# Four edits to a fused two-layer kernel: two Wo tiles inside the last attention units, five weight splits at the end of the gate stage, one code tile decoded earlier, the root table loaded first

## The chip, the cores and the metric

The kernel runs on one core of a Trainium2 chip. The metric is the device time of one execution in microseconds (us). TensorE (PE) multiplies, VectorE (DVE) and ScalarE (ACT) work on tiles, GpSimd (POOL) does almost nothing here, and SyncE (SP) issues nearly all transfers.

## The reference

The input x is 1024 tokens (2 x 512) of 512 numbers. Four blocks follow, each as `x = x + layernorm(block(layernorm(x)))`:

- A: weights stored as 4-bit codes (16 fixed levels, one scale per 64 inputs) with low-rank additions. `attn = (q + k + v) / 3` of three linear maps, `x1 = x + o(attn)`, then `x1 + down(silu(gate(x1)) * up(x1))` with 1792 inner columns.
- B: `x @ W_base + b` plus 8 low-rank experts whose weights are the sparsemax of router logits.
- C: causal attention with 32 query heads of 16 numbers, one shared key and value head and a linear position bias, then Wo.
- D: 8 experts `relu(x @ W_e + b_e)`, of which the two with the largest gate logits are averaged.

## The kernel before

All arithmetic that matters is done as pairs of 16-bit halves: a matrix is split into a high half (rounded to f16) and a low half (the rest), and a product is three TensorE passes, high x high, high x low, low x high (`product`). For a weight, `piece_high(i)` on ScalarE makes the high half from a staged f32 copy and `piece_low(i)` on VectorE the low half (through the helper `low`, L884); each of the 9 such weights is a *piece* with its own stage buffer, and the semaphore `piece` counts finished low halves. The engines follow programs written out by hand, in fixed order; every wait is a semaphore.

**The start (block A, decode).** The codes come in 29 tiles of 128 x 1024, two at a time. Each tile n is decoded by `warp(n)` on VectorE (L900, L902), six `line` activations (a parametric ReLU) on ScalarE (L649) and `scaled(n)` on VectorE (L914). Time in this stage is counted in quarters qq, in which each engine does a fixed list. Tiles 0 to 3 are q and k, tiles 4 and 5 are v; for v, `add_lora`, `w_high` (ScalarE) and `w_low` (VectorE, L919) follow, and then TensorE begins the first product with `first_half` (L1331). Between these lie the statistics of x (`x_moments`, L932/934), whose variances ScalarE turns into roots (`x_deviation`, L675) and VectorE into normalised tiles (`x_norm`). x comes in two loads of 1 MB; the second (tiles 4 to 7) is queued behind codes 4 and 5. ScalarE's functions need a table in place: the first line loads one (0.74 us), the first root another (21.63 us) that serves the lines as well, the gate's silu a third.

**The gate stage and the mixture (blocks A and B).** Products of gate and up run until about 261 us, then down and the mixture run in 10 steps of the loop over `STEPS_B`: TensorE's products for one token tile of down, the norms in between (`moments`, `residual`, `ln_in` on VectorE, `deviation` on ScalarE), the router and base products of the tile before. Base, router, the low-rank factors and the bias (pieces 0 to 3) are staged apart and split when the gate stage is over; q, k, v, wo and gate (pieces 4 to 8) share one 8 KB buffer `STAGE`, so each is loaded when the one before it is split, in the steps 0, 2, 3 and 4 (`piece_at`). x is read again from memory before the first step, since its buffer held other data.

**The attention (block C).** It runs in 40 *units* (query tile, half of the heads, key tile): scores, an exponential on ScalarE, `weigh` (the product with V, L1577), and when a group of units ends, VectorE copies the one PV bank (`sums`, L1154), TensorE transposes it (`turn`) and VectorE divides (`divide`). The row maximum of each query tile must be in the row 6 of `QX` before the tile's first unit: VectorE reduces, TensorE transposes, ScalarE negates, and SyncE copies it out to memory and back (`minus_max_rows`, L508 and L512); TensorE waits for it (`m_in`) at the tile's first unit, for the last tile unit 32. The eight expert matrices (1 MB each) pass through two stage buffers; `split_expert(e)` on VectorE (L1031 and L884) makes both halves, at the units in `split_at`; the load of expert e + 2 waits for the split of expert e. SyncE issues experts 0 and 1 ahead of the rows 2 to 7, the others behind row 7.

**The tail (Wo and block D).** A loop of 11 steps; in step s: transposes of attention tile s (`aT`), transposes of the normalised tile s - 2 (`TD`), the 8 expert products of tile s - 3, the gate product `z` of tile s - 2 and the Wo product `w` of tile s. All results pass through one ring of 8 PSUM banks in this order. Before the first step TensorE waits until every attention bank is free. VectorE and ScalarE follow: high and low half of aT, statistics and residual of C (`moments`, `residual`), the norm for D, the gate's ranking, the biased expert outputs. Experts 6 and 7 are split in step 2.

## Time and profile before

| | us |
|---|---|
| median of 3 runs (lowest, highest) | 826.84 (825.53, 827.97) |
| the profiled execution's own time | 826.98 |
| its span (first to last instruction) | 825.2 |
| busy: PE, DVE, ACT | 737.3 (89%), 612.3 (74%), 416.8 (51%) |
| chain that ended last: PE, DVE, ACT, issue, DMA | 72%, 15%, 7%, 3%, 2% |

The page's picture of the span, 40 slices of 20.6 us, a digit being tenths of a slice in which the engine was busy:

```profile
PE   0369999999999799899779899999978999999996
...
DVE  6997989999975367654678676667868877776666
ACT  6998999999984211211101454554742323223222
...
PEclk9979999999999899999869999999999999999999
```

PEclk is the granted clock of TensorE in tenths of full speed. The chain is followed back from the last instruction: at each step to what released it, or to the instruction before it on its engine. A timeline row gives start, duration, engine, line, operation, operands and count; in brackets stands how long the engine had been idle and who released it.

### The profile page before, as it was taken

The page shows a single profiled execution, that of the slowest core. Times are in us where ns is not written, and L with a number is a line of the kernel's source. Part 1 is how long each engine was busy: PE and PEld are TensorE (multiplying, and loading weights), DVE is VectorE, ACT ScalarE, POOL GpSimd, SP SyncE. Part 2 cuts the span into 40 slices and gives each one's busy share as a digit, 9 for nine tenths or more (in the row PEclk, how much of TensorE's full clock was granted, in tenths as well). Part 3 has the DMA queues.
Part 4 walks back from the last instruction along what each step waited for, and adds up shares of the span by engine and source line. Part 5 has one row for each costly group of instructions (what it writes and reads, how often), then busy time and mean ns, then how long its engine had stood idle before and what let it go on. Part 6 is the DMA issues. An engine that isn't in the chain of part 4 may idle for free.

```text
span 825.2 us, 10538 instructions
## 1 busy us (share of the span) xinstructions
PE 737.3 (89%) x4046; PEld 347.5 (42%) x4046; DVE 612.3 (74%) x1072; ACT 416.8 (51%) x571; POOL 6.0 (1%) x18
## 2 busy tenths in 40 slices
PE   0369999999999799899779899999978999999996
PEld 0234444444444355454545335333223444444442
DVE  6997989999975367654678676667868877776666
ACT  6998999999984211211101454554742323223222
POOL 0200000000000000000000000000000000000000
PEclk9979999999999899999869999999999999999999
DMA  9941212312502201207022902000250000000000
GB/s 327 263 133 67 88 64 76 103 52 73 153 29 105 101 2 51 29 15 140 5 27 51 211 2 104 2 2 1 103 204 1 2 14 13 14 1 14 14 14 25
DMA packets 22938, 55.59 MB, mean 67 GB/s; under 512 B 4313, under 2 KB 11801, under 8 KB 20617
## 3 DMA queue, kind: packets, MB, share of 16 engines
q1 hardware_dynamic: 22312, 51.89, 21.5%
q0 software_dynamic: 576, 3.03, 1.4%
q8 instruction: 32, 0.52, 0.3%
q14 instruction: 18, 0.14, 0.1%
HBM read 49.38 MB, written 5.54 MB: 67 GB/s over the span
## 4 chain that ended last, share of the span: by engine, by line
PE 72%; DVE 15%; ACT 7%; issue 3%; DMA 2%; SPq 0%; DVEq 0%; ACTq 0%
PE psum L1285 41%; PE psum L1495 7%; ACT arena L649 4%; PE psum L1454 4%; PE psum L1577 4%; PE psum L1417 3%; DVE arena L1088 3%; DVE arena L884 3%; PE psum L1562 2%; ACT arena L635 2%; PE psum L1537 2%; PE psum L1276 2%; PE psum L1455 1%; DMA arena<-in_w_q 1%; DVE arena L1154 1%
## 5 line engine op out<-in xcount | busy, mean ns | idle before, releaser
L1285 PE MATMUL psum<-arena 128*128 128x512 f16 (+3 forms) x1984 | 386.2, 353 | 5.9 <-DVE arena L884 5.8
L1285 PEld LDWEIGHTS psum<-arena 128*128 128x128 f16 x1984 | 178.7, 98 | 209.6 <-issue 6.5
L649 ACT ACTIVATE arena<-arena 128x1024 f32<-128x1024 f32 x174 | 171.2, 1059 | 5.8 <-DVE arena L902 5.7
L1088 DVE TENSOR_REDUCE arena<-psum 128x1 f32<-128x512 f32 (+3 forms) x176 | 107.7, 638 | 42.0 <-PE psum L1455 40.4
L804 ACT ACTIVATE arena<-psum 128x1024 f32<-128x1024 f32 x80 | 80.6, 1023 | 68.3 <-PE psum L1564 35.9
L635 ACT ACTIVATE arena<-psum 128x512 f16<-128x512 f32 (+1 forms) x74 | 39.7, 567 | 104.9 <-PE psum L1417 47.6
L833 ACT ACTIVATE arena<-arena 128x512 f32<-128x512 f32 x64 | 45.6, 721 | 89.3 <-DVE arena L1214 89.2
L1454 PE MATMUL psum<-arena 80*128 80x128 f16 (+3 forms) x256 | 72.5, 323 | 10.0 <-DVE arena L1088 7.9
L884 DVE SCALAR_TENSOR_TENSOR arena<-psum,arena 128x512 f16<-128x512 f32 (+1 forms) x74 | 45.6, 642 | 47.5 <-ACT arena L635 47.5
L1495 PE MATMUL psum<-arena 128*128 128x512 f16 (+1 forms) x370 | 75.8, 357 | 0.0
L1214 DVE SCALAR_TENSOR_TENSOR arena<-psum,arena 128x512 f32<-128x512 f32 x64 | 43.6, 689 | 38.9 <-PE psum L1285 37.5
L1276 PE MATMUL psum<-arena 128*128 128x128 f32 x160 | 26.1, 315 | 45.5 <-DVE arena L944 31.0
L635 ACT ACTIVATE arena<-arena 128x512 f16<-128x512 f32 (+6 forms) x63 | 52.8, 871 | 21.2 <-DVE arena L1015 8.5
L1562 PE MATMUL psum<-arena 80*128 80x512 f16 x160 | 58.2, 384 | 2.5 <-DVE arena L1088 2.1
L632 ACT ACTIVATE arena<-arena 128x1 f32<-128x1 f32 x56 | 11.4, 203 | 84.5 <-DVE arena L849 84.5
L1455 PE MATMUL psum<-arena 128*128 128x128 bf16 x256 | 54.0, 235 | 0.0
L1495 PEld LDWEIGHTS psum<-arena 128*128 128x128 f16 x370 | 34.1, 99 | 34.3 <-issue 2.2
L1276 PEld LDWEIGHTS psum<-arena 128*128 128x128 f32 x160 | 22.4, 165 | 50.5 <-issue 32.3
L1577 PE MATMUL psum<-arena 128*32 128x512 f32 x320 | 42.6, 604 | 0.8 <-DVE arena L1154 0.4
L1454 PEld LDWEIGHTS psum<-arena 80*128 80x128 f16 x256 | 26.5, 104 | 37.8 <-DVE arena L1088 26.0
L1223 DVE TENSOR_TENSOR arena<-arena 128x512 f32<-128x512 f32 x56 | 38.3, 684 | 2.0 <-ACT arena L833 2.0
L900 DVE SCALAR_TENSOR_TENSOR arena<-arena 128x1024 f32<-128x1024 int32 x29 | 35.3, 1218 | 4.7 <-DMA arena<-in_codes_attn 4.7
(101 smaller groups left out, 660.3 us busy)
## 6 DMA issues: line engine op xcount, KB each, us to landing
arena<-in_w_e SPq DMA_DIRECT2D x8, 1024.0 KB, 4.8
arena<-in_codes_gu SPq DMA_DIRECT2D x14, 512.0 KB, 4.9
arena<-in_codes_attn SPq DMA_DIRECT2D x8, 512.0 KB, 11.0
arena<-in_x SPq DMA_DIRECT2D x4, 1024.0 KB, 7.4
arena<-q_half SPq DMA_DIRECT2D x32, 128.0 KB, 4.4
arena<-in_codes_down SPq DMA_DIRECT2D x7, 512.0 KB, 4.7
arena<-in_scales_down SPq DMA_DIRECT2D x14, 256.0 KB
q_half<-arena SPq DMA_DIRECT2D x16, 128.0 KB, 2.0
```

Source lines behind the costliest of these rows:

```text
L635: nc.scalar.activation(dst, src, ACT.Copy, scale=scale).then_inc(sig, 1)
L649: nc.scalar.activation(WB[n % 8], WB[n % 8], ACT.Prelu, bias=bias, scale=scale, alpha=slope).then_inc(S("line"), 1)
L804: nc.scalar.activation(PT4[:, u % 2, 2 * half:2 * half + 2, :], ring_sc.at(key), ACT.Exp).then_inc(ring_sc.free(key), 1)
L884: V.scalar_tensor_tensor(out=dst, in0=src, scalar=scale, in1=hi, op0=ALU.mult, op1=ALU.subtract).then_inc(sig, 1)
L1088: V.tensor_reduce(MX[:, tt, h:h + g], ring.at(key)[:, 0:g * w].rearrange("p (g w) -> p g w", g=g), AX_X, ALU.max).then_inc(ring.free(key), 1)
L1276: ins = nc.tensor.transpose(ring.at(key)[:, P * k:P * k + P], src[:, P * k:P * k + P], IDF)
L1285: ins = mm(dst, l, r, start=(i == 0), stop=(i == len(pairs) - 1))
L1454: mm(dst, QX[0:QROWS, h + i, P * tt:P * tt + P], KX[0:QROWS, 512 * b:512 * b + w], start=True, stop=True)
L1455: ins = mm(dst[:, w - P:w], IDB, MASKQ, start=False, stop=True, skip_group_check=True)
L1495: ins = mm(*parts[i], start=(i == 0), stop=(i == len(parts) - 1), skip_group_check=True)
L1562: ins = mm(dst, KX[0:QROWS, keys], QX[0:QROWS, h:h + 4, tile], start=True, stop=not ends_here)
L1577: ins = mm(ring_pv.at(key)[32 * g:32 * g + 32, :], V1[:, 4 * (tt // 4) + j, :], PT4[:, u % 2, g, :], start=(j == 0), stop=ends(u), skip_gr ...
```

## The change

- *Root table.* ScalarE takes one root of a zero before its first line, so the table that serves roots and lines is loaded at the start. Another root, of no use otherwise, is taken at the end of the gate stage.
- *v's codes.* `warp(4)` moves from qq 5 to qq 3, ahead of the statistics of tiles 4 to 7, and `scaled(0)` and `scaled(1)` from qq 4 to just behind it.
- *Weights.* The pieces are renumbered: q, k, v, wo and gate first, then base, router, factors and bias. The five have stage buffers of their own (in the code buffers and in the room of `b_e`), which SyncE loads together when the last `w_low` is done; they share one semaphore count. They are split in qq 63 to 66, behind the last gate product's work, and ahead of base. The mixture's steps hold no piece any more; TensorE's first router product waits for all nine.
- *Wo.* Transposes of attention tiles 0 and 1 at unit 35, their Wo products at units 37 and 39, in a ring of two banks of their own; their halves on ScalarE at unit 35, on VectorE at unit 36; the statistics of tile 0 at unit 39. Tile 2's transposes go behind the last unit, ahead of the last `turn`, then TD of tile 0, the Wo product of tile 2 and z of tile 0, and the loop begins at step 3. In it TD comes behind the first two expert products. D's normalised tiles and the biased expert outputs have other buffers.
- *Experts.* `split_at` moves two units ahead, and expert 2's load goes in front of `minus_max_rows(7)`; experts 6 and 7 are split behind the first gate ranking.

The diff, cut to its core:

```diff
+        XN_D = grid(152 * K, 2, D)
...
+        STAGE_EARLY = [at(140 * K, KC * D), BEB[:, 0:KC * P], BEB[:, KC * P:KC * P + KC * HD], at(132 * K, KC * D),
+                       BEB[:, KC * P + KC * HD:KC * P + KC * HD + KC * NE]]
...
+        LEAD = 2
+        LEAD_AT = NU - 5
...
+        ring_lead = Ring(S, "lead", banks(0, 2), [(kind, t) for kind in ("aT", "w") for t in range(LEAD)])
...
-        ring_tail = Ring(S, "tail", banks(0, 8), tail)
+        ring_tail = Ring(S, "tail", banks(2, 6) + banks(0, 2), tail)
...
-        piece_at = {0: [4], 2: [5], 3: [6], 4: [7, 8]}
-        split_at = {30: [0], 32: [1], 34: [2], 35: [3], 37: [4], 38: [5]}
+        N_EARLY = 5
+        early_piece_at = {63: [0], 64: [1, 2], 65: [3], 66: [4]}
+        split_at = {28: [0], 30: [1], 32: [2], 33: [3], 35: [4], 36: [5]}
...
             ring_main.wait_full(sp, ("u", 9, HF - 1))
-            load_piece(0)
+            load_piece(N_EARLY)
+            sp.wait_ge(S("w_low"), N_HU - 4)
+            for i in range(N_EARLY):
+                load_piece(i)
             ring_main.wait_full(sp, ("u", OC - 1, HF - 1))
-            for i in range(1, N_FIRST):
+            for i in range(N_EARLY + 1, NW):
                 load_piece(i)
...
                 for tt in range(2, TT):
+                    if tt == TT - 1:
+                        load_piece(NW + 2)
                     minus_max_rows(tt)
...
+            act.wait_ge(S("cum_zero"), 1)
+            nc.scalar.activation(SD["D", "x"][:, 0, :], CUM[:, 0, 0:1], ACT.Sqrt).then_inc(S("table"), 1)
+            act.wait_ge(S("table"), 1)
...
+                for i in early_piece_at.get(qq, []):
+                    piece_high(i)
...
-                if q == 0:
+                if q == 0 and p != 1:
                     for n in duo(p - 1):
                         scaled(n)
...
-                if q in (1, 2):
+                if qq == 3:
+                    warp(4)
+                    for n in duo(0):
+                        scaled(n)
+                if q in (1, 2) and qq != 5:
                     for n in duo(p + 1)[q - 1:q]:
                         warp(n)
...
+            for u in range(NU + 2):
+                if u == LEAD_AT + 1:
+                    for t in range(LEAD):
+                        a_low(t)
...
+                if u == NU - 1:
+                    c_moments(0)
...
+            c_residual(0)
+            c_moments(1)
+            a_low(LEAD)
+            d_in(0)
+            c_residual(1)
+            divide(2 * TT - 1)
+            t_low("D", 0, ring_tail, ("TD", 0))
+            d_in(1)
+            gate(0)
+            split_expert(NE - 2)
+            split_expert(NE - 1)
+            for s in range(LEAD + 1, STEPS_D):
...
-                        pe.wait_ge(S("piece"), N_FIRST)
+                        pe.wait_ge(S("piece"), NW)
...
+                if u == LEAD_AT:
+                    ring_max.wait_all_free(pe)
+                    for t in range(LEAD):
+                        a_transposes(t)
+                if u == LEAD_AT + 2:
+                    out_product(0)
+                if u == LEAD_AT + 4:
+                    out_product(1)
+                if u == NU + 1:
+                    a_transposes(LEAD)
                 if 1 <= u <= NU:
                     weigh(u - 1)
                 if ends(u - 2):
                     turn(group(u - 2))
...
+            d_transposes(0)
+            out_product(LEAD)
+            gate_product(0)
...
+            for s in range(LEAD + 1, STEPS_D):
+                t = s - 3
                 if s < TT:
+                    a_transposes(s)
+                for e in range(2):
+                    expert(e, t)
+                if s - 2 < TT:
+                    d_transposes(s - 2)
+                for e in range(2, NE):
+                    expert(e, t)
+                if s - 2 < TT:
+                    gate_product(s - 2)
+                if s < TT:
+                    out_product(s)
```

## Rows read from the trace of the kernel before

**Rows 1.** Windows: us, busy of each engine (count), PE clock, DMA share, GB/s

```profile
261.00:264.00 3.00, 3.00 (x16) 1.37 (x14) 1.38 (x2) 2.16 (x2) 0.00 (x0) 1.00 0.60 196
...
264.00:268.00 4.00, 4.00 (x21) 1.78 (x19) 3.66 (x4) 1.97 (x4) 0.00 (x0) 1.00 0.98 367
...
281.90:286.70 4.80, 4.80 (x14) 2.29 (x15) 0.69 (x2) 0.60 (x1) 0.00 (x0) 0.53 0.00 0
...
609.60:632.10 22.50, 15.23 (x79) 7.61 (x77) 12.72 (x28) 4.70 (x10) 0.00 (x0) 0.85 0.16 57
...
626.60:815.00 188.40, 188.34 (x974) 89.42 (x975) 138.96 (x301) 54.91 (x95) 0.00 (x0) 0.99 0.03 11
```

**Rows 2.** Timeline, start of the program: start, us, engine, line, operation [idle, releaser]

```profile
21.63 1.28 ACT L675 ACT_TABLE_LOAD   x1
...
22.09 0.69 DVE L932 BATCH_NORM_STATS2 arena<-arena 128x6 f32<-128x512 f32 x1 [3.54 <-DMA arena<-in_x]
...
25.30 2.35 DVE L914 SCALAR_TENSOR_TENSOR arena<-arena 128x1024 f32<-128x1024 f32 x2
...
26.15 0.47 ACT L675 ACTIVATE arena<-arena 128x1 f32<-128x1 f32 x4
...
32.72 1.22 DVE L900 SCALAR_TENSOR_TENSOR arena<-arena 128x1024 f32<-128x1024 int32 x1
...
54.49 1.06 ACT L635 ACTIVATE arena<-arena 128x1024 f16<-128x1024 f32 x1 [0.59 <-DVE arena L961]
...
56.95 7.39 PE L1331 MATMUL psum<-arena 128*128 128x512 f16 x24 [7.38 <-DVE arena L919]
```

**Rows 3.** Timeline, from the last gate product to the mixture

```profile
256.55 1.22 DVE L919 TENSOR_TENSOR arena<-arena 128x1024 f16<-128x1024 f32 x1
...
264.31 4.24 DVE L884 SCALAR_TENSOR_TENSOR arena<-arena 128x2048 f16<-128x2048 f32 x4 [1.11 <-ACT arena L635]
...
273.59 1.91 ACT L635 ACTIVATE arena<-arena 128x2048 f16<-128x2048 f32 x1 [6.42 <-DMA arena<-in_w_q]
...
277.75 0.69 DVE L847 BATCH_NORM_STATS2 arena<-psum 128x6 f32<-128x512 f32 x1
...
281.89 1.11 PE L1276 MATMUL psum<-arena 128*128 128x128 f32 x4 [4.66 <-DVE arena L879]
```

**Rows 4.** Timeline, PE in the fourth mixture step

```profile
338.70 0.39 PE L1503 MATMUL psum<-arena 128*128 128x512 f16 x1 [2.45 <-DVE arena L884]
```

**Rows 5.** Timeline, from the last unit to the expert products

```profile
608.55 1.07 PE L1577 MATMUL psum<-arena 128*32 128x512 f32 x8 [0.31 <-ACT arena L804]
...
614.51 4.22 PE L1285 MATMUL psum<-arena 128*128 128x512 f16 x12 [1.42 <-DVE arena L884]
...
632.12 23.77 PE L1285 MATMUL psum<-arena 128*128 128x512 f16 x120
```

**Rows 6.** DMA issues: the expert loads by tile; the gate weight on the DMA view

```profile
DMA to landing us min/median/max: 4.7/4.8/10.0
...
arena<-in_w_gate SPq DMA_DIRECT2D x1, 16.0 KB, 1.8
```

**Rows 7.** Timeline, units 30 to 32

```profile
583.00 0.69 DVE L1154 COPY arena<-psum 128x512 f32<-128x512 f32 x1 [2.08 <-PE psum L1577]
...
584.85 2.29 DVE L884 SCALAR_TENSOR_TENSOR arena<-arena 128x2048 f16<-128x2048 f32 x1
...
588.45 1.04 PE L1562 MATMUL psum<-arena 80*128 80x512 f16 x4
```

**Rows 8.** Timeline, SyncE's DMA issues in the attention

```profile
463.24 0.91 SPq L503 DMA_DIRECT2D arena<-in_w_e  x2
...
465.74 0.34 SPq L508 DMA_DIRECT2D minus_max<-arena  x1
...
473.92 0.52 SPq L512 DMA_DIRECT2D arena<-minus_max  x1
...
583.70 0.31 SPq L508 DMA_DIRECT2D minus_max<-arena  x1
```

More of the change, by code:

```diff
@@ L1033, in split_expert @@
                 low(EW[e][1], w, WSCALE, EW[e][0], S("piece"))
-            for i in range(1, N_FIRST):
+            for i in range(N_EARLY, NW):
                 piece_low(i)
@@ L1136, in _ @@
                     row_maxima((s, i))
-                for i in piece_at.get(s, []):
-                    piece_low(i)
                 if has_a:
@@ new lines, in expert @@
+            def expert(e, t):
+                if t == 0:
+                    pe.wait_ge(S("piece"), NW + e + 1)
+                key = ("e", e, t)
+                ring_tail.wait_free(pe, key)
+                product(ring_tail.at(key), [halves(XT, k, slice(P * t, P * t + P)) for k in range(KC)],
+                        [halves(EW[e], k, slice(0, D)) for k in range(KC)]).then_inc(ring_tail.full(key), 1)
+            d_transposes(0)
+            out_product(LEAD)
+            gate_product(0)
```

159 lines of the change are left out of this document (82 added, 77 removed).

## The prediction

> **What bounds the kernel now.** (Times of the new kernel below are on today's time axis, each stage by itself.) I read the page's engine shares and chain of waits first, then a table of windows by stage, then the timelines where the windows show TensorE idle. TensorE is busy for 89% of the span and is 72% of the chain, so I look for its gaps and ask of each edit whether it shortens one. The expert products are the plain case: from 626.6 to 815.0 TensorE is busy 188.34 of 188.40 us [rows 1]; nothing there is to be had. Four gaps are touched by the change. At the start TensorE waits 7.4 us for v's weight and begins at 56.95 [rows 2]. Between the gate stage and the mixture it waits 4.66 us, and until 286.7 it then runs at a granted clock of 0.53 [rows 1, 3]. In the fourth mixture step it waits 2.45 us, behind the load and split of the gate weight [rows 4]. From the last attention product (end 609.6) to the first uninterrupted run of expert products (632.12) it is busy 15.23 of 22.5 us at clock 0.85 [rows 1, 5].
>
> **The start.** VectorE sets the chain: it idles 3.54 us until x's second half lands at 22.09, and from there works without a gap to the first low half of v's weight, which releases TensorE at 56.95 [rows 2]. The change puts warp(4), two instructions of 1.22 us [rows 2], into that idle time, and the two scalings of 2.35 us [rows 2] ahead of the statistics of tiles 4 to 7. From 18.5 that makes 2.45 + 2.35, so these statistics start at 23.3 in place of 22.09, 1.2 us late; but they end at 26.5 with the scalings already behind them (27.65 today), 1.2 us ahead, and where warp(4) is gone at 32.72 VectorE gains its 2.4 us too: 3.5 us at the second x_norm. What is late next is ScalarE. Its roots of tiles 4 to 7 now wait for the late statistics until about 26.6, where they end at 26.6 today [rows 2]: the table load removed at 21.63 (1.28 us, [rows 2]) turns into waiting there. The new load at the start costs nothing, as ScalarE has no work before its first line at 7.4. So ScalarE stays where it was, less its own waits for others: about 0.4 us between its transposes' evictions and the 0.59 us ahead of v's first high half at 54.49 [rows 2]. Sum: TensorE starts 0.9 us earlier. Bounds: 0, if ScalarE gains nothing, and 2.0, if v's scaling (51.98 today, possible from 49.9) sets the end. I take 0.9, the nearer to the rows; from there the stage is a chain of TensorE, ScalarE and VectorE in fixed order, which moves as one.
>
> **The weights.** "Early" is relative. SyncE loads the five (2.41 MB) only when the last low half of the down weight is done, since their room is the code buffers', and that is at 257.8 [rows 3]; behind that wait on its queue stand the router, its factors, the bias and x again, whose own conditions come at 261 to 263, so none of them is held. All five share one count. At the 367 GB/s that SyncE's loads reach in 264 to 268 [rows 1] they need 6.5 us and about 1.8 us to land, what the small gate weight takes alone [rows 6]: 266.1. That is after the last gate product's eviction, so ScalarE's first high half ends at 268.0 (1.91 us, [rows 3]). VectorE then has nine low halves in a row: base's four, 4.24 us [rows 3], and q, k, v, wo and gate: 2.25 each for the two with 2048 columns (2.29 with its tail, [rows 7]), by their columns 0.62, 0.15 and 0.12 for the others, 5.4. With the two memsets it reaches the first statistics of the mixture at 277.8. Today these start at 277.75, behind q's load and split [rows 3]. So the gap at 281.89 and its slow clock stay: 0.1 us lost. x again has landed by then (5.3 MB from 257.8: about 274), and the router product, which now waits for all nine, finds them. The root's table is again loaded beside VectorE's low halves. Bounds: 1 us gained, and 5.8 us lost if the five land at 196 GB/s, the rate of 261 to 264 [rows 1].
>
> In the fourth step nothing is loaded or split any more: the 2.45 us [rows 4] go, and the steps beside it, in which TensorE has no gap, stay. Bounds 2.0 and 2.7.
>
> **The attention's end.** Expert 2's load is put in front of the minus-max row of the last query tile on SyncE's queue, and it waits for expert 0's split, which moves from unit 30 to unit 28. VectorE is free from 580.9, as its idle time of 2.08 us before 583.00 shows, and a split takes 3.5 us (583.6 to 587.1) [rows 7]. So the split ends at 584.4, and the copy out of the PV bank, today at 583.00, comes at 584.4: the one PV bank is freed late, and TensorE is 1.0 us late at unit 32 (588.45 today, [rows 7]). The row's copy is issued at 584.8 instead of 583.70 [rows 8], and behind a megabyte. What that costs the trace shows once: the same copy issued at 465.74, behind two expert loads issued from 463.24, let its successor go only at 473.92 [rows 8]. One load takes 4.8 us in the median [rows 6]: the copy lands at about 589.3, the second one, back into QX, at 591.3, and TensorE waits 1.85 us more at unit 32. Of these 2.85 us some 0.45 are a wait for the PV bank behind a split at unit 33 today, which then falls away: at unit 34 TensorE is 2.4 us late. Bounds of the row's wait: 0 (no queueing) and 7.4 us, worked out in the fourth rival.
>
> The Trainium skill (DMA: Bandwidth & Descriptors, Queues, rings and completion order) says that each DMA engine takes a ring's descriptors in order, but that a later copy may finish its write before an earlier one. By the second half the row could overtake the megabyte and unit 34 would be 1.5 us late in place of 2.4; the row at 473.92 speaks for no overtaking [rows 8].
>
> Next TensorE gets the work of the two tiles inside the units: two sets of transposes (0.45 us each at full clock, where four at half clock with a wait took 1.11, [rows 3]) and two products of twelve matmuls (2.6 us each: 108 such and 12 narrow ones take 23.77, [rows 5]). These are moved, not saved, since it is busy there; they fill two short waits (0.7 us, of which 0.31 stands in [rows 5]). Five splits sit closer together, so the copy of the PV bank at unit 37 comes 0.8 us late. The last weighing, 608.55 today [rows 5], starts at 608.55 + 2.4 + 0.9 + 5.2 + 0.8 - 0.7 = 617.15 and ends at 618.15.
>
> **The way into the experts.** What remains on the path is VectorE's chain. From a tile's first statistics to the transposes of its norm it takes 4.14 us in the mixture (277.75 to 281.89, [rows 3]). Here the first statistics and root (1.15) are taken at unit 39 and the second root (0.3) runs beside VectorE's next steps, which leaves 2.7; the last PV copy (0.7), the statistics of tile 1 (0.9) and a low half (0.7) stand between: 618.15 + 5.0 = 623.15. The root's table (1.28 us) and C's first root lie in the 3 us in which TensorE finishes. TensorE then makes TD0 (0.65), w2, z0 (0.7), the next transposes (0.45). It has waited 3.5 us for TD0. w2 at full clock is 2.6 us, at half 5.1; the row nearest is the first Wo product of today, 4.22 us behind several waits, the last of 1.42 us [rows 5], and I take that. The first expert starts at 629.15. Today it starts at 632.12 with TD1 done (0.45): equal to 631.67. Gain 2.5 us. Bounds: 0.5 lost, if nothing of the two tiles' work is hidden, to 6 gained, with no wait at unit 32 and full clock. Experts 6 and 7 are split behind gate(0), by about 637; TensorE needs them at 645, so that is covered by 8 us.
>
> **Sum.** 0.9 - 0.1 + 2.45 + 2.5 = 5.75 us from the profiled execution's 826.98 (span 825.2, 1.8 around it): 821.2. That execution lies 0.14 above the median of 826.84: 821.0.
>
> **Rivals.** *The transition goes better.* For it: TensorE idles 7.3 of the 22.5 us and runs at 0.85 in the rest [rows 1], and if the row is not held and the clock stays up, the gain there is 6 and the time 817.5. Against: row 473.92. *The transition gives nothing*: the splits hold the PV bank more often than I count, and the moved work arrives later by as much as it is shorter after: 821.0 + 2.5 = 823.5. For it: VectorE was busy for most of the units into which the splits move. *The five do not come early enough*: at 196 GB/s they land at 271.9, the mixture starts 5.8 us later, 826.8, no change; this is also the case in which the change doesn't do what it says. Against: 367 GB/s in the next window. *Slower, by the row at unit 32*: if the expert load lands as late as the slowest of today's (10 us, [rows 6], with another megabyte before it), the row is in place at 596.9; TensorE waits 7.4 in place of 1.85 us, and resumes at the lower clock, as after the 7.4 us at 56.95, where 24 matmuls took 7.39 instead of 5.2 [rows 2]: 5.55 + 2.2 more is 828.8. It decides against the change once the row comes after about 595.5. Against: only one load stands before it here.
>
> **Chances.** My forecast 0.50 (its own range 818.5 to 823.5), better transition 0.20, nothing from it 0.15, late weights 0.09, slower 0.06. What a measurement of this kernel can tell from no change is about 0.3%, 2.5 us: below 824.3 is faster. The first three make 0.85, of which 0.04 fall short; the late weights are no change, the rest slower, with a little over from them: faster 0.81, same 0.13, slower 0.06. The range leaves out the slower case, half of the late weights and the far end of the better one: 815.5 to 825.5.
>
> **What would show it.** At the start: the first Wv product near 56.1, and a wait of ScalarE for the statistics at 25. In the mixture: the five on the chip near 266, nine low halves without a gap, a TensorE wait of some 4.7 us with clock 0.5 after it, and no wait in the fourth step. In the attention: the minus-max copy behind expert 2's load, TensorE idle at unit 32. In the tail: TD0 near 623 less the 3.3 us gained before it, and 2.5 us gained until the first expert. A mixture that starts before 276 or after 280 (less 0.9), or no idle time at unit 32, would prove a term wrong.

## The result, and the profile after

The changed kernel takes 820.62 us (median of four runs, 820.12 to 822.31) against 827.4 us for the kernel before (four runs, 825.53 to 828.44): ratio 0.9922, 95% interval 0.9904 to 0.994. So it is 0.8% faster, 6.5 us by the ratio, with an interval of 5.0 to 7.9 us. The profiled execution took 820.43 us; its span is 818.6 us against 825.2, 6.6 us less, and the rest of this text divides those 6.6 us.

The list of TensorE's waits in the changed kernel (engine and line waiting, releaser: us in all, times, longest) is the shortest way to see what went and what came:

```profile
PE psum L1333 <- DVE arena L905: 13.1, 3, 5.1
...
PE psum L1371 <- DMA arena<-lora_half: 5.1, 1, 5.1
PE psum L1388 <- DVE arena L945: 3.2, 1, 3.2
...
PE psum L1618 <- DMA arena<-minus_max: 1.8, 1, 1.8
...
PE psum L1342 <- DVE arena L886: 0.9, 1, 0.9
```

The 2.45 us of the fourth mixture step [rows 4] are no longer there. The wait ahead of the first m product (L1388) is 3.2 us where it was 7.4 [rows 2], but that is not a gain of 4.2 us: TensorE now waits earlier, 5.1 us for the low-rank factors that v's weight needs (L1371), where it did not wait before. Of the other new waits the prediction had the 1.8 us for the minus-max row, and it had neither those 5.1 us nor the 0.9 us behind L886. L1333 is the transposes: their three waits are 5.07, 4.94 and 3.11 us, of which the first stood at 4.66 [rows 3] and the second at 4.94 too. In the timeline of TensorE (start, duration, engine, line, operation, operands, count, in brackets idle time and releaser) these are the places:

```profile
49.05 3.34 PE L1371 MATMUL psum<-arena 96*128 96x512 f16 x8 [5.14 <-DMA arena<-lora_half]
...
55.61 2.72 PE L1388 MATMUL psum<-arena 128*128 128x512 f16 x6 [3.21 <-DVE arena L945]
...
280.83 1.12 PE L1333 MATMUL psum<-arena 128*128 128x128 f32 x4 [5.07 <-DVE arena L905]
...
586.57 1.04 PE L1618 MATMUL psum<-arena 80*128 80x512 f16 x4 [1.82 <-DMA arena<-minus_max]
...
617.66 1.12 PE L1333 MATMUL psum<-arena 128*128 128x128 f32 x4 [3.11 <-DVE arena L905]
...
635.91 5.34 PE L1342 MATMUL psum<-arena 128*128 128x512 f16 x24 [0.92 <-DVE arena L886]
```

Read against the rows of before, the first m product comes 1.34 us earlier (55.61 against 56.95, [rows 2]), the first gate product 1.46 us earlier (112.18 against 113.64) and the mixture's first transposes only 1.06 us earlier (280.83 against 281.89, [rows 3]): the weights cost 0.4 us at the mixture's start. Why they do is in the timeline of ScalarE and VectorE between the gate stage and the mixture:

```profile
265.08 7.88 ACT L648 ACTIVATE arena<-arena 128x2048 f16<-128x2048 f32 x9 [4.07 <-DMA arena<-in_w_gate]
...
267.02 9.49 DVE L910 SCALAR_TENSOR_TENSOR arena<-arena 128x2048 f16<-128x2048 f32 x9 [5.28 <-ACT arena L648]
...
276.69 0.64 DVE L873 BATCH_NORM_STATS2 arena<-psum 128x6 f32<-128x512 f32 x1
```

ScalarE waits for the last of the five weights (265.05), VectorE makes nine low halves without a gap, and the statistics follow at once. The windows (busy time of PE, PEld, DVE, ACT and POOL with counts, granted clock of TensorE, DMA share, GB/s) show what lies behind the two longest waits that the change touches:

```profile
276.00:280.80 4.80, 0.00 (x0) 0.00 (x0) 3.96 (x12) 0.41 (x2) 0.00 (x0) 0.71 0.00 0
280.80:285.50 4.70, 4.67 (x15) 2.31 (x16) 0.74 (x2) 0.60 (x1) 0.00 (x0) 0.57 0.00 0
...
614.60:617.60 3.00, 0.00 (x0) 0.00 (x0) 2.86 (x9) 0.41 (x2) 0.00 (x0) 0.73 0.00 0
617.60:624.00 6.40, 6.33 (x32) 3.32 (x33) 3.98 (x14) 0.80 (x2) 0.00 (x0) 0.59 0.01 3
```

After each wait TensorE is busy, but at a clock near its lower level. This was so at the mixture's start of the kernel before too (0.53, [rows 1]).

### The profile page after: what moved, and what is told of

It is laid out like the page before. It is cut to its first block, busy times and chain, and to the rows that moved or that the text cites. A ratio compares the mean times of both kernels' runs of the same rounds, so it can differ in the third digit from the quotient of the medians.

```text
span 818.6 us, 10552 instructions
## 1 busy us (share of the span) xinstructions
PE 736.6 (90%) x4046; PEld 346.8 (42%) x4046; DVE 610.6 (75%) x1072; ACT 415.8 (51%) x572; POOL 5.6 (1%) x18
## 3 DMA queue, kind: packets, MB, share of 16 engines
HBM read 49.38 MB, written 5.54 MB: 67 GB/s over the span
## 4 chain that ended last, share of the span: by engine, by line
PE 70%; DVE 15%; ACT 8%; DMA 3%; issue 3%; SPq 1%; DVEq 0%; ACTq 0%
PE psum L1342 39%; PE psum L1551 7%; ACT arena L662 6%; PE psum L1510 4%; PE psum L1633 4%; DVE arena L1119 3%; DVE arena L910 3%; PE psum L1474 3%; PE psum L1593 3%; PE psum L1618 2%; ACT arena L648 2%; PE psum L1333 2%; PE psum L1511 1%; DVE arena L1183 1%; PE psum L1620 1%
## 5 line engine op out<-in xcount | busy, mean ns | idle before, releaser
L1333 PE MATMUL psum<-arena 128*128 128x128 f32 x160 | 26.0, 308 | 42.9 <-DVE arena L970 29.8
L1333 PEld LDWEIGHTS psum<-arena 128*128 128x128 f32 x160 | 21.6, 159 | 48.8 <-issue 31.1
```

Source lines behind the costliest of these rows:

```text
L1333: ins = nc.tensor.transpose(ring.at(key)[:, P * k:P * k + P], src[:, P * k:P * k + P], IDF)
```

## The experiments

The stages are bounded by products of TensorE that every trace has: the first m product, the first gate product (24 matmuls behind a wait of 1.5 us, at 112.18 in the changed kernel), the mixture's first transposes, the projection that waits 1.3 us (375.07), the row-maximum product that waits 4.24 us (416.65), and the row-maximum product that waits 0.53 us just ahead of unit 28 (570.12), called the mark of unit 28. A single profiled execution fixes the length of a late stage far better than its time fixes the total: the kernel before, run 15 times beside the first four experiments, lay between 825.70 and 830.14 us, while its last stage, from the mark of unit 28 to the end of the span, was 250.37 to 250.44 us in all four traces that had that stage unchanged. Not every stage is so steady: from the first m product to the first gate product, where no experiment changes anything, it took 56.09 to 57.59 us over all 13 traces. So the experiments are read by stage, and by their times only where these allow it.

**The four parts, each by itself.** *The table alone* (the kernel before, with this edit):

```
+            act.wait_ge(S("cum_zero"), 1)
+            nc.scalar.activation(SD["D", "x"][:, 0, :], CUM[:, 0, 0:1], ACT.Sqrt).then_inc(S("table"), 1)
+            act.wait_ge(S("table"), 1)
             for qq in range(4 * STEPS_A):
```

> The kernel before, with the root table loaded first and nothing else. Theory: VectorE's statistics set the roots of tiles 4 to 7, so the 1.28 us that ScalarE no longer spends at 21.6 turn into waiting for those statistics, and the lora high half still ends within 0.1 us of its place (19.45 in the kernel before); VectorE reaches the gate stage's first product at the same time, TensorE's idle time ahead of the first m product stays at 7.4 us; time within 0.5 us of the kernel before. Rival (the table load was on the path): TensorE's idle time there falls by about 1.3 us to 6.1 and the gate stage starts 1.3 us earlier.

Measured: 828.34 us in one run, against 827.43 for the kernel before. The first m product starts at 57.17 [7.05 us idle]; without the edit 56.95 [7.38]. The table is worth nothing by itself, as the theory has it, but only half by its way: the root of tile 7 waits 0.59 us for its statistics, ScalarE's next lines start at 25.75, 0.8 us earlier than before (26.52), and that is then waited for TensorE's first transposes (0.81 us ahead of their evictions, which did not wait before). VectorE sets the start here, and x's second half lands 0.23 us later in this trace (22.32 for 22.09).

*The codes alone*, with the table left where it was:

```
-                if q == 0:
+                if q == 0 and p != 1:
                     for n in duo(p - 1):
                         scaled(n)
...
-                if q in (1, 2):
+                if qq == 3:
+                    warp(4)
+                    for n in duo(0):
+                        scaled(n)
+                if q in (1, 2) and qq != 5:
```

> The kernel before, with v's codes warped and scaled in the place where the second half of x is awaited, and the root table left where it was (between the first and second half of x). Theory: the move of warp(4) and the two scaled products alone gives the start's gain, since VectorE then fills its 3.54 us wait for x: TensorE's idle time ahead of the first m product falls from 7.4 to about 3.2 us as in the changed kernel (3.21), its first m product starts at 55.6 to 55.9 instead of 56.95. Rival (move and table need each other): with the load still at 21.6 the roots of tiles 4 to 7 come late by up to 1.3 us, VectorE waits for them, and the first m product starts no earlier than 56.5.

TensorE's row, and the window of ScalarE's work up to v's first high half in this kernel:

```profile
55.57 2.72 PE L1335 MATMUL psum<-arena 128*128 128x512 f16 x6 [2.57 <-DVE arena L919]
```

```profile
26.60:53.20 26.60, 17.29 (x56) 9.25 (x56) 24.52 (x36) 26.60 (x34) 3.46 (x7) 0.91 0.87 217
```

and the same window of the kernel before, up to the high half at 54.49 [rows 2]:

```profile
26.60:54.50 27.90, 15.36 (x56) 9.94 (x56) 27.43 (x39) 26.86 (x34) 3.78 (x7) 0.94 0.75 213
```

The whole of the start's gain comes from the codes: 55.57 here, 55.61 with the table too. ScalarE was idle for 1.04 of 27.9 us before, and for none of 26.6 us now; that is what the start gained, 1.0 of the 1.4 us, and ScalarE is now the limit of this stage. Over the traces of all kernels the first m product starts at 55.51 to 55.67 in eight of the nine that have the move (56.07 in the ninth), and at 56.73 to 57.21 in the four that don't.

A second limit stands close behind. The low-rank factors go out to memory and back by GpSimd's queue (`lora_half`), and in all nine kernels with the move TensorE waits 4.1 to 6.5 us for them, in none of the four without. In the ninth (*What the clock takes*, below) they come last, at 50.35; the addition of the low-rank product then waits, and ScalarE behind it:

```profile
52.35 1.22 DVE L987 TENSOR_TENSOR arena<-psum,arena 128x1024 f32<-128x1024 f32 x1 [1.64 <-PE psum L1371]
```

```profile
53.61 1.06 ACT L648 ACTIVATE arena<-arena 128x1024 f16<-128x1024 f32 x1 [0.38 <-DVE arena L987]
```

An estimate from these rows: a faster ScalarE would gain at most the 1.08 us that VectorE waits for it ahead of the low half (54.23 in the changed kernel), and nothing in a trace like the ninth. Why the factors come back later than before, though they leave earlier (29.27 for 30.50 in the changed kernel), no run shows. The kernel with the codes alone took 824.39 us in its one run, 3 us below the median of before, more than the stage explains; a single run can't settle that.

*Wo alone*:

```
-            for u in range(NU + 3):
+            for u in range(NU + 2):
+                if u == LEAD_AT + 1:
+                    for t in range(LEAD):
+                        a_low(t)
...
+                if u == LEAD_AT + 2:
+                    out_product(0)
+                if u == LEAD_AT + 4:
+                    out_product(1)
```

> The kernel before, with only the first two tiles of Wo (transposes, halves, products) moved into the last attention units, with the order of the experts' splits and of VectorE's work that goes with it; the start and the five weights are as before. Theory: 3.0 us gained in the transition to the first expert and 1.1 us lost again where the fifth product of the first tile waits for the bank that the third tile's residual frees (wait of 0.9 us), so 1.9 us faster in all: ratio 0.9977, about 825.3 against 827.2. TensorE's wait for the minus-max row at unit 32 is about 1.8 us here too. Rival: if the transition gains only because the weights come sooner, nothing or a loss (827 or more).

The splits of the experts two units earlier and expert 2's load in front of the row go with it, as in the change. Measured: 825.62 us (ten runs), ratio 0.9973, interval 0.9956 to 0.9989. In its trace the last stage, from the mark of unit 28 (574.13) to the end (822.7), is 248.57 us; 250.41 before (574.79 to 825.2), 248.48 in the changed kernel. So Wo is worth 1.9 us, whatever is done about the weights, and the new waits behind unit 31 belong to it:

```profile
590.68 1.04 PE L1613 MATMUL psum<-arena 80*128 80x512 f16 x4 [1.92 <-DMA arena<-minus_max]
...
640.05 1.24 PE L1336 MATMUL psum<-arena 128*128 128x512 f16 x5 [0.92 <-DVE arena L883]
```

*The weights alone*:

```
-        piece_at = {0: [4], 2: [5], 3: [6], 4: [7, 8]}
+        early_piece_at = {63: [0], 64: [1, 2], 65: [3], 66: [4]}
...
+            sp.wait_ge(S("w_low"), N_HU - 4)
+            for i in range(N_EARLY):
+                load_piece(i)
```

> The kernel before, with only the five weights loaded and split ahead of the mixture; the start and Wo are as before. Theory: the mixture's start comes about 0.4 us later (nine low halves in one row of 9.5 us on VectorE, TensorE's first transposes wait for them), the fourth step is 2.6 us shorter (14.65 against 17.29), the rest is as before: 2.2 us faster, ratio 0.9973. Rival A (the 0.77 us of the projections belong to the weights): 3.0 us faster. Rival B: the move costs the mixture's start as much as it gains the fourth step, 827 us.

Measured: 823.81 us (six runs), ratio 0.9946, interval 0.9929 to 0.9963. By stage: from the first gate product (114.80) to the row-maximum product that waits 4.24 us (420.05) it takes 305.25 us. In the five kernels with the five weights early and the rest of that stretch as here it takes 304.3 to 305.3 us (mean 304.7), in the four kernels without 306.8 to 308.1 (mean 307.4): 2.65 us gained, between the theory's 2.2 and rival A's 3.0: some 0.4 us of it lie behind the projections (from the one that waits to that row-maximum product, 41.56 to 41.79 us against 41.94 to 42.11). The mixture's first transposes come late here as well: 168.80 us after the first gate product, 168.65 in the changed kernel, 168.14 to 168.25 in three of the four kernels without (169.72 in the fourth). By its times it gained 3.6 us between the medians, and the interval starts at 3.1; the profiled run was the slowest of the six, and has the 57.59 us named above. Where the last microsecond lies no trace shows.

**The row behind the expert's load.** The prediction had TensorE stopped at unit 32 because SyncE sends a megabyte ahead of the row. Undone in the changed kernel:

```
-                    if tt == TT - 1:
-                        load_piece(NW + 2)
...
-            for i in range(NW + 3, NW + NE):
+            for i in range(NW + 2, NW + NE):
```

> The changed kernel, with the load of expert 2 put back behind the last minus-max row on SyncE (as in the kernel before). Theory: the row of 8 KB that took 4.5 us behind the 1 MB load takes under 2 us again, so TensorE's wait of 1.82 us for minus_max at unit 32 goes; but the load now lands later and split(2), which already waited 0.90 us for it, waits about 1 us longer, so that unit 34 starts 0.5 to 1.8 us earlier than in the changed kernel (counted from unit 28) and of this at least 0.5 us is left at the last weighing. Rival: the splits on VectorE set the last units, and the last weighing comes no earlier (within 0.2 us), the wait at unit 32 only moves to a later one.

SyncE's issues in the changed kernel (load, row out, row back), and then in this one:

```profile
579.72 0.36 SPq L514 DMA_DIRECT2D arena<-in_w_e  x1
580.13 0.43 SPq L519 DMA_DIRECT2D minus_max<-arena  x1
584.62 0.49 SPq L523 DMA_DIRECT2D arena<-minus_max  x1
```

```profile
579.87 0.31 SPq L519 DMA_DIRECT2D minus_max<-arena  x1
581.25 0.48 SPq L523 DMA_DIRECT2D arena<-minus_max  x1
581.78 17.57 SPq L514 DMA_DIRECT2D arena<-in_w_e  x5
```

The row, alone, is out after 1.4 us; behind the load it took 4.5. But then expert 2's split waits for its load, and the copy behind it on VectorE's queue frees the PV bank late:

```profile
586.73 1.23 DVE L1060 TENSOR_SCALAR arena<-arena 128x2048 f16<-128x2048 f32 x1 [1.50 <-DMA arena<-in_w_e]
...
590.94 1.07 PE L1631 MATMUL psum<-arena 128*32 128x512 f32 x8 [2.12 <-DVE arena L1181]
```

Unit 32 starts 0.9 us late against the kernel before (2.79 in the changed kernel), but unit 34 already 2.9 (2.58), and the last two weighings start 41.23 us after the mark of unit 28 here (570.96 to 612.19), 40.98 us in the changed kernel (570.12 to 611.10). The rival holds: 1.8 us of waiting become 2.1 us one unit later. The order on SyncE is not what sets the length of these units; the chain load, split, copy does. The kernel took 819.20 us in its one run; what its trace gains on the changed kernel lies behind these units, in the clock (*What the clock takes*). (The 0.90 us which the expectation gives to expert 2's split was expert 3's.)

**The wait that was missed.** The fifth product of the first tile writes the bank in which the third Wo product stood, and that bank is freed by the third tile's residual (L886). VectorE makes this residual behind the splits of experts 6 and 7. One of them moved:

```
             split_expert(NE - 2)
-            split_expert(NE - 1)
...
                     d_in(t)
+                if s == LEAD + 1:
+                    split_expert(NE - 1)
```

> The changed kernel, with the split of expert 7 moved behind the third tile's residual, statistics and input of the experts (expert 6 stays where it was). Theory: the third tile's residual comes 3.5 us earlier, the bank it frees is free in time, TensorE's 0.92 us wait at the fifth product of the first tile (635.91 in the changed kernel) goes, and everything behind it, the end too, comes 0.9 us earlier; TensorE waits nowhere else in the first tile's eight products. Rival: the wait moves to the eighth product (expert 7 not split in time) or to the ring slots that the experts' outputs free late; then the fourth tile's transposes come at the same time as before, counted from the first expert product.

TensorE from the first tile's products on, with no wait left (49 products in one row):

```profile
629.20 0.60 PE L1334 MATMUL psum<-arena 128*128 128x128 f32 x4
629.64 10.74 PE L1343 MATMUL psum<-arena 128*128 128x512 f16 x49
```

From the first expert product to the transposes behind the first tile's products it takes 24.05 us (624.02 to 648.07) against 25.13 in the changed kernel (624.03 to 649.16): 1.1 us, the wait and a little more. 819.31 us in its one run.

**The transition.** What holds the experts' first transposes 3.11 us? By the rows it is VectorE's chain from the last weighing's copy to the norm, and VectorE stood idle 6.6 us ahead of that copy:

```
+                if u == NU + 1:
+                    c_residual(0)
                 if ends(u - 2):
                     sums(group(u - 2))
...
-            c_residual(0)
+            d_in(0)
             c_moments(1)
             a_low(LEAD)
-            d_in(0)
...
-            a_high(LEAD)
             deviation("D", "x", 0, EPS)
+            a_high(LEAD)
```

> The changed kernel, with the first tile's residual and statistics put ahead of the last weighing's copy on VectorE, the root that follows them ahead of the third tile's high half on ScalarE, and the third tile's low half behind the first experts' input. Theory: VectorE's chain copy, residual, statistics, root, input (613.09 to 617.6) sets the transition, not the Wo product; the residual then runs in VectorE's 6.6 us wait ahead of the copy, TensorE's wait of 3.11 us ahead of the experts' first transposes falls below 0.6 us, the first expert product comes 2.3 to 3.0 us earlier, and part of it (0.9 to 1.3 us) is lost again at the fifth product, whose bank waits for the same VectorE queue: 1.2 to 2.0 us faster, ratio 0.998. Rival: TensorE then waits as long for the third tile's low half or the gate's halves, and the first expert product comes within 0.5 us of where it is.

```profile
615.31 0.66 PE L1334 MATMUL psum<-arena 128*128 128x128 f32 x4
...
616.84 2.76 PE L1343 MATMUL psum<-arena 128*128 128x512 f16 x12 [0.87 <-DVE arena L910]
...
632.66 1.67 PE L1343 MATMUL psum<-arena 128*128 128x512 f16 x7 [0.89 <-DVE arena L886]
```

Measured: 817.07 us (four runs), ratio 0.9877, interval 0.985 to 0.9903. The transposes wait for nothing, a wait of 0.87 us follows them, and the first expert product starts 49.96 us after the mark of unit 28 (570.84 to 620.80) against 53.91 (570.12 to 624.03). That is 3.95 us, more than the 2.3 to 3.0 expected: 2.0 us of waiting, and the rest goes with the clock, 1.00 from 611 to 629 in this trace. The fifth product waits as before, but nothing is lost beyond that: expected were 1.2 to 2.0 us in all, measured 4.0 by this stage (248.48 to 244.46) and 3.3 by the spans (818.6 to 815.3).

**The mixture's start.** Nine low halves stand ahead of the first statistics, and only four of them are needed in the first step. Here the list of weights begins with these four (base, router, its factors, bias), then come Wo (4), q (5), and k, v and gate (6 to 8); the last four are loaded behind x:

```
+        N_FIRST = 4
+        piece_at = {1: [4], 2: [5], 3: [6, 7, 8]}
...
+            load_piece(0)
+            sp.wait_ge(S("w_low"), N_HU - 4)
+            load_piece(N_FIRST)
...
+            for i in range(N_FIRST + 1, NW):
+                load_piece(i)
...
                 row_maxima((s, 1))
+                for i in piece_at.get(s, []):
+                    piece_low(i)
                 if has_a:
                     sparsemax(a)
```

> The changed kernel, with the four weights that the first step needs split ahead of the mixture as in the kernel before, Wo loaded ahead of them, q, k, v and gate loaded behind x, and these five split inside the first three steps, in the place where VectorE waits 1.7 us for the router product of each step (Wo in the first, q in the second, the three small ones in the third). Theory: the nine low halves in a row (9.5 us) set the first statistics, not the down product, which is done 6 us earlier; the first statistics come at about 271 instead of 276.7, TensorE's wait of 5.07 us ahead of the first transposes goes or is under 0.7 us, it stays at its full clock there (in the changed kernel ten products then took 3.87 us, at full clock 2.2), and the steps stay 14.65 us long: 5 to 7 us faster, ratio 0.992 to 0.994 of the changed kernel. Rival A: x lands no earlier than 271 and the down product sets the statistics: 2 to 3 us faster. Rival B: the splits of 2.29 us inside the steps each cost TensorE a wait of 2 us as in the fourth step of the kernel before: no more than 2 us faster.

Its timeline at the mixture's start, and the windows before and behind the transposes:

```profile
262.91 4.24 DVE L910 SCALAR_TENSOR_TENSOR arena<-arena 128x2048 f16<-128x2048 f32 x4 [1.11 <-ACT arena L649]
...
269.98 0.64 DVE L873 BATCH_NORM_STATS2 arena<-psum 128x6 f32<-128x512 f32 x1
...
275.67 0.60 PE L1333 MATMUL psum<-arena 128*128 128x128 f32 x4
276.10 2.32 PE L1551 MATMUL psum<-arena 128*128 128x512 f16 x10
```

```profile
269.90:275.70 5.80, 5.80 (x29) 2.65 (x28) 3.47 (x11) 0.41 (x2) 0.00 (x0) 1.00 0.36 134
275.70:280.40 4.70, 4.70 (x40) 3.01 (x39) 3.36 (x6) 2.68 (x3) 0.00 (x0) 1.00 0.02 3
```

Measured: 814.47 us (four runs), ratio 0.9853, interval 0.9817 to 0.9889. TensorE does not wait at all between the down products and the transposes, the clock stays at 1.00, and from the first gate product to the projection that waits 1.3 us it takes 255.64 us (112.24 to 367.88) against 262.89 (112.18 to 375.07): 7.25 us. What holds the first statistics now is x, read again: VectorE waits 2.71 us for it, until 269.86. The two long low halves inside the first steps, 2.28 us each, cost TensorE nothing: they stand where VectorE waits for the router product.

**What the clock takes.** In both stages the wait and the slow clock behind it went together. To part them, TensorE was given work in the waits and nothing else was moved:

```
+                if a == 0:
+                    ring_s.wait_free(pe, ("TB", 0))
+                    for i in range(22):
+                        mm(ring_s.at(("TB", 0)), *parts[0][1:], start=True, stop=True, ...)
                 if has_a:
                     pe.wait_ge(S("Bxn"), a + 1)
...
+            ring_tail.wait_free(pe, ("TD", 0))
+            for i in range(12):
+                mm(ring_tail.at(("TD", 0)), XT[0][:, 0, P:2 * P], WOW[0][:, 0, 0:D], start=True, ...)
             d_transposes(0)
```

> The changed kernel with idle work for TensorE in two of its waits: 22 matmuls of 512 columns (whose sum is thrown away) ahead of the mixture's first transposes, where it waits 5.07 us, and 12 ahead of the experts' first transposes, where it waits 3.11 us. Nothing else moves, so VectorE, the weights and the splits come at the same times. Theory: the clock that falls behind such a wait costs time of its own, beside the wait: with TensorE busy the granted clock stays 1.00 there, the ten down products behind the first transposes take 2.2 to 2.4 us instead of 3.87, the third Wo product with the gate product 3.1 us instead of 5.0, and the kernel is 1.5 to 3.5 us faster with the two waits still there in length (22 x 0.22 and 12 x 0.22 us of them filled). Rival: the clock behind the waits was chance (in the run with expert 2's load behind the row it stayed at full speed behind the same 3.11 us), and the filler changes less than 0.7 us.

```profile
277.00:282.30 5.30, 4.92 (x23) 2.06 (x21) 4.42 (x13) 0.41 (x2) 0.00 (x0) 1.00 0.00 0
282.30:286.80 4.50, 4.43 (x37) 2.92 (x38) 1.26 (x6) 0.88 (x2) 0.00 (x0) 1.00 0.02 4
613.60:617.00 3.40, 2.88 (x15) 1.20 (x14) 3.26 (x10) 0.41 (x2) 0.00 (x0) 1.00 0.02 5
617.00:622.00 5.00, 4.98 (x37) 2.82 (x38) 4.65 (x16) 1.40 (x3) 0.00 (x0) 1.00 0.00 0
```

Measured: 817.4 us (four runs), ratio 0.9875, interval 0.9849 to 0.99. From the mixture's first transposes to the projection that waits 92.27 us (282.37 to 374.64) against 94.24: 1.97 us. From the experts' first transposes to their first product 4.09 us (616.91 to 621.00) against 6.37: 2.28 us. Work whose result is thrown away makes the kernel 3 us faster by the spans. But the rival has a point too, for the second wait: behind the same 3.11 us at TD0 the kernel with the row first kept its full clock and needed 4.08 us (618.76 to 622.84) where the changed kernel needed 6.37. Its window there:

```profile
618.70:628.00 9.30, 9.22 (x56) 4.81 (x57) 8.85 (x23) 1.40 (x3) 0.00 (x0) 1.00 0.01 2
```

Two more traces have that wait unfilled: Wo alone needed 6.55 us at a granted clock of 0.58 (621.6 to 628.1), the late split 5.54 us at 0.69 (618.5 to 624.0). So what clock follows a wait of 3.11 us is a matter of the execution too, and the 2.28 us are its price in the changed kernel's profiled one. Behind the longer wait at the mixture's start (4.55 to 6.12 us in the nine kernels that have it unfilled) the clock was 0.50 to 0.64 each time. The Trainium skill (TensorE: Matmul & The Clock Gate, Part 1) says that the clock is set by how busy the array has been recently, and that the number of slow matmuls at a kernel's start differs from run to run; the four traces of the 3.11 us wait show such a difference in the middle of a kernel.

**The three together**, and then a third wait filled as well:

> The changed kernel with the three edits that stood alone so far: base and its three split first and the other five inside the first three steps; the first residual ahead of the last copy; expert 7's split behind the third tile's input. Theory: the three lie in stages that don't overlap, so their gains add: 6.8 us by the spans of the first (818.6 to 811.8), 2.5 to 3.3 of the second, 0.9 to 1.1 of the third, to a span of 807 to 809 us, ratio 0.976 to 0.979 against the kernel before; no wait of TensorE above 0.9 us is left from unit 33 to the end, and none ahead of the mixture's first transposes. Rival: with the residual ahead, expert 6's split or the third tile's residual is late at another product, and of the third edit nothing is left: 808.5 us or more.

Measured: 809.42 us (five runs), ratio 0.9772, interval 0.9747 to 0.9798; span 807.5 us. The three gains by span, 6.8, 3.3 and 1.1 us, add to 807.4. From unit 33 to the end TensorE has no wait above 0.87 us. This version is faster than the kernel before and than the changed one.

```
+                if s == TT:
+                    ring_s.wait_free(pe, ("TB", a))
+                    for i in range(20):
+                        mm(ring_s.at(("TB", a)), XT[0][:, 0, P * c:P * c + P], BW[0][:, 0, :], start=True, ...)
```

> The kernel with the three edits together, with 20 more matmuls of 512 columns (whose sum is thrown away) in the one wait of TensorE that is left with a slow clock behind it and products on the path: 4.94 us ahead of the last tile's transposes in the mixture (393.39; the granted clock of the 8.7 us behind it was 0.70). Theory: with the wait filled the clock stays at 1.00, the eight transposes take 1.04 us instead of 1.97, the first 16 row-maximum products and the router product behind them finish 1.9 us sooner, and the stage up to the wait at 410.29, which hangs on them through the router weights and the base product, is 1.3 to 2.0 us shorter: ratio 0.975 to 0.976 against the kernel before. Rival: VectorE's row maxima set that stage, and it stays within 0.4 us.

The window behind that wait, first with the three edits, then with the wait filled:

```profile
393.30:402.00 8.70, 8.61 (x65) 7.10 (x66) 6.31 (x20) 1.48 (x3) 0.00 (x0) 0.70 0.00 0
```

```profile
393.40:402.00 8.60, 8.10 (x83) 5.76 (x84) 6.87 (x20) 1.70 (x4) 0.00 (x0) 1.00 0.00 0
```

Measured: 808.09 us (five runs), ratio 0.9763, interval 0.9744 to 0.9781. From these transposes to the row-maximum product that waits 4.24 us it takes 15.42 us (393.33 to 408.75) against 16.90 (393.39 to 410.29): 1.5 us, in the range of the theory. Of this 1.1 us is left in the spans (807.5 to 806.4); the two intervals overlap, so that the times alone would not show it.

## Why the prediction was right, and where its steps were off

The time came out at 820.6 for 821.0 predicted, which is closer than its terms are: 0.4 us more at the start, 0.2 in the fourth step and 0.6 that were not predicted stand against 0.3 more lost at the mixture's start and 0.6 less gained in the way into the experts. That these cancel so far is luck. Term by term:

- *The start*, 0.9 predicted, 1.34 measured in this trace. The argument held at its surprising place, that the table load removed turns into waiting: roots of tiles 5 to 7 wait 0.34, 0.59 and 0.59 us for their statistics and end at 26.68, where 26.6 was predicted. The term of ScalarE's own waits (0.4 and 0.59) is 1.04 us in the trace, and all of it went; what the sum lacked is 0.3 us that its activations take less when nothing stands between them (the four evictions from 32.27 take 2.03 us; before, with two waits of 0.45 us in all, they took 2.74). That the table is worth nothing follows from the prediction, and the first experiment shows it. Not foreseen was TensorE's new wait for the low-rank factors; in this trace it costs nothing.
- *The weights at the mixture's start*, 0.1 lost predicted, 0.4 lost. On the axis of before (1.46 us later, by the first gate product: 112.18 for 113.64) the five landed at 266.5, predicted 266.1, and the first statistics start at 278.15, predicted 277.8. The term was right in its mechanism and small in its error. What it took as given, that the gap and the slow clock stay, was true of this change and not of the stage: put in another order the same splits cost none of it, and the 7.25 us of that experiment are more than all four parts of the change gained together.
- *The fourth step*, 2.45 predicted. The step, from its transposes at 326.39 to the next at 341.05, is 14.66 us, 17.28 before (327.69 to 344.97): 2.62 us.
- *The attention's end.* TensorE's wait for the row was predicted at 1.85 us and is 1.82; unit 32 was to be 2.85 us late and is 2.79 (on the axis of before, counted from the mark of unit 28), unit 34 was to be 2.4 late and is 2.58. The rule of the Trainium skill weighed there (DMA: Bandwidth & Descriptors, Queues, rings and completion order), by which the row might have overtaken the megabyte and unit 34 come 1.5 us late (by the prediction's own terms, 2.4 less 1.85, it would be 0.55), does not show here: the row let its successor go at 584.62, when the load ahead of it was in place too (its split starts at 584.45). What the prediction got wrong here is what an unheld row would give: it treats the row's wait as the price of the new order, and without that wait the split waits instead, with unit 34 later by 0.3 us and not earlier.
- *The way into the experts*, 2.5 predicted, 2.97 measured at the first expert product, and 1.9 at the end. The failing step is the sentence that the splits of experts 6 and 7 are covered by 8 us. They are, for their own products; but behind them on VectorE's queue stands the third tile's residual, which frees the bank that the fifth product writes. The prediction named what each split was for, and not who stood behind it in the queue. The rest of the step is near: TD0 came 0.8 us earlier than worked out (617.66, on the axis of before 622.3 for 623.15), and the way from there to the first expert product took 6.37 us for 6.0, at the slow clock that the prediction had only half assumed.
- *Not predicted*: the some 0.4 us behind the projections (part of the 2.65 us above), and 0.2 us from there to the mark of unit 28 (153.44 to 153.58 in the five kernels with the weights as in the change, 153.66 to 153.75 in the four without). What ends sooner there is not found.

The terms as they stand in the experiments: 1.4 (codes), 2.65 (weights, with their loss at the mixture's start), 0.2 (units up to 28), 1.9 (Wo), 0 (table): 6.15 us, by the timed ratio 6.5 with an interval of 5.0 to 7.9. In the two traces, one against the other, the five stretches up to those bounds gain 1.34, 0.12, 2.95, 0.26 and 1.93 us, which is the 6.6 of the spans. Of the rivals, the two that gave more or nothing in the transition were both a part of the truth, 3 us gained and 1.1 lost again. The late weights at 196 GB/s didn't come: 2.4 MB landed between 256.33 and 265.05, other loads not counted.

## What to carry to other kernels

When work is moved on an in-order engine, follow the instructions that stand behind it on the same queue, and who waits for those; the moved work's own deadline is only half of the question. Before work is moved out of a stage, ask which of it the next stage needs first, since a split made early in the wrong order can hold the whole next stage, as five of nine low halves did here. And a wait of TensorE can be dearer than its length, as behind the waits of 3.1 to 5.1 us here: read the granted clock in the window behind it, and either take the wait away or, if its chain can't be shortened, put work into it.

## What the runs showed of the hardware that was not expected

- The clock behind a wait cost 1.97, 2.28 and 1.5 us in three places (waits of 5.07, 3.11 and 4.94 us), and thrown-away matmuls in the waits gave that back. Behind the same 3.11 us the clock was 0.58, 0.59, 0.69 and 1.00 in the four traces that have it unfilled.
- An 8 KB row sent behind one 1 MB load on the same queue let its successor go after 4.5 us, ahead of it after 1.4 us; before the change two loads ahead made it 8.2 us [rows 8].
- A table load on ScalarE took its 1.28 us and no more: the one at 272.98 is followed by the next activation at 274.27. At the start it could be left in place or taken out with no change: with the codes moved, ScalarE's next lines begin at 26.55 with the load there and at 26.59 without, since the roots then wait for VectorE's statistics.
- The round trip of the low-rank factors through memory let TensorE go at 47.92 to 50.35 in the nine kernels with the codes moved, 2.4 us apart, with one and the same program up to there in all but the table.
